# A third mixture of experts as 32 fixed blocks of 128 capacity rows, with its FFT and routing ahead and the last attention's chains behind

## The edit

The third mixture becomes sparse. Each expert owns 128 rows in DRAM, its capacity, so there are always 32 blocks and no table of blocks. For each batch four columns of slots are computed, and each column of each 128 tokens is scattered with one indirect DMA: 64 scatters of 144-number rows that carry the slots, weights and the token number. Eight groups of four blocks are loaded, run and sent back with 32 indirect DMAs, and each batch loads four rows for each token and adds them. The FFT and routing of all four batches stand in steps 32 to 71 of the second mixture's loop; that loop had 46 blocks and ends with them before the change. All four chains of the last attention stand behind the third mixture, four steps apart. The bits of core code:

```diff
+ROW2, CAP2, E2 = 144, 128, 32
+MIX2 = dict(add=(32, 34, 53, 56), mom4=(33, 36, 54, 57), ln4=(34, 37, 55, 58), halves=(35, 38, 55, 58), to=(36, 40, 56, 59),
+            mul=(37, 41, 57, 60), back=(38, 42, 58, 61), upd=(39, 43, 59, 62), mom5=(40, 44, 60, 63), ln5=(41, 45, 61, 64),
+            xt=(42, 46, 62, 65), logits=(43, 47, 63, 66), score=(44, 48, 64, 67), choose=(45, 49, 65, 68), cum=(46, 50, 66, 69),
+            slots=(47, 51, 67, 70))
+SCAT2 = [(48, 48, 49, 49, 50, 50, 51, 51, 52, 52, 52, 52, 53, 53, 53, 53),
+         (54, 54, 54, 55, 55, 55, 56, 56, 56, 57, 57, 57, 58, 58, 58, 58),
+         (67, 67, 67, 67, 68, 68, 68, 68, 69, 69, 69, 69, 70, 70, 70, 70), (71,) * 16]
...
+CH = dict(add=-1, mom6=0, scl6=1, xt6=2, scores=3, exp=4, norm=5, pt=6, ptc=7, val=7, up=8, scl7=9, xt7=10, logits=12, top=13,
+          choose=14, cum=16, slots=17, scatter=18)
+CH_STEP = 4
+CH_END = CH_STEP * (B - 1) + CH["scatter"] + 4
 def chain_at(n, step):
-    return CH_LATER.get((n, step), CH_BASE[n] + CH[step])
-def chain_at_pe(n, step):
-    g = chain_at(n, step)
-    return g - PE_LAG if n < 3 and g < SH_AT + PE_LAG else g
-SH_UP = {SH_AT + t: i for i, t in enumerate((0, 1, 2, 5, 9, 10, 14, 15, 18, 19, 20, 21))}
...
+            sp.wait_ge(q["f_upd"], past["f_upd"] + B)
+            for i in range(N_L3):
+                load_layer3(i)
+            sp.wait_ge(q["f_add"], past["f_add"] + B)
+            sp.wait_ge(d_scat2, S2_BASE + 16 * 16 * B)
+            for g in range(NG2):
+                src = s2[512 * g:512 * g + 512, :].rearrange("(e p) c -> p e c", p=128)
+                sp.dma_start(xe2[:, 4 * g:4 * g + 4, :], src).then_inc(d_xe2[g], 16)
+            sp.wait_ge(d_y2, Y2_BASE + 16 * E2)
             for b in range(B):
-                sp.wait_ge(d_wt2, WT2 + 16 * (b + 1))
-                for c in range(ROUTED[2]):
-                    w = b * ROUTED[2] + c
...
-                    pool.wait_ge(q["um_done"], k - CB[2] + 1)
-                    if c == 0:
-                        pool.sem_inc(q["h_done"], 1)
-                        return
-                    w = b * ROUTED[2] + c - 1
-                    pool.wait_ge(d_w1[w % 3], WB2[w % 3] + 32 * (w // 3 + 1))
-                    if w:
-                        pool.wait_ge(q["w_used"], w)
-                    pool.tensor_tensor(hb[:, k % 4, :], hb[:, k % 4, :], wsb[:, w % 3, :], ALU.mult).then_inc(q["w_used"], 1)
-                    pool.wait_ge(q["w_used"], w + 1)
-                    pool.sem_inc(q["h_done"], 1)
-                    return
...
+            def dispatch2(n, j):
+                k, i = divmod(j, 4)
+                if j == 0:
+                    pool.wait_ge(q["f_idx"], past["f_idx"] + n + 1)
+                    pool.wait_ge(q["f_ln5"], past["f_ln5"] + n + 1)
+                    pool.wait_ge(q["f_tok"], 1)
+                    if n == 0:
+                        pool.wait_ge(d_zero, 16 * (NZ + 2))
+                pool.indirect_dma_start(s2, bass.IndirectOffsetOnAxis(idx2[:, n, k, i:i + 1], 0), xs2[:, TB * n + k, :], None,
+                                        bounds_check=last_slot, oob_is_err=False).then_inc(d_scat2, 16)
+            def back2(e):
+                if e % 4 == 0:
+                    pool.wait_ge(q["f_ye"], past["f_ye"] + e // 4 + 1)
+                    pool.wait_ge(q["f_meta"], past["f_meta"] + e // 8 + 1)
+                pool.indirect_dma_start(y2, bass.IndirectOffsetOnAxis(idb2[:, e:e + 1], 0), xe2[:, e, 0:128], None,
+                                        bounds_check=last_row2, oob_is_err=False).then_inc(d_y2, 16)
+            def mix2(g):
...
+            def mix2(g):
+                if at2(g, "add", 0):
+                    pool.wait_ge(q["w_sb"], 1 + SPECTRA)
+                    pool.memset(xs2[:, :, 137:ROW2], 0.0)
+                    pool.tensor_copy(xs2[:, :, 136], tokid).then_inc(q["f_tok"], 1)
+                for n in range(B):
+                    if at2(g, "mom4", n):
+                        rsqrt2(4, n)
+                    if at2(g, "mom5", n):
+                        rsqrt2(5, n)
+                for n in range(B):
+                    for j in range(16):
+                        if g - LOOP1 == SCAT2[n][j]:
+                            dispatch2(n, j)
             def dispatch(n, j):
...
+                        if g == chain_at(n, "scatter") + j // 2:
+                            scatter(n, j)
...
+            def up2(g):
+                pe.wait_ge(q["f_xec"], past["f_xec"] + g + 1)
+                if g >= 2:
+                    pe.wait_ge(q["f_hm"], past["f_hm"] + g - 1)
+                else:
+                    pe.wait_ge(q["f_ssil"], past["f_ssil"] + B)
+                for i in range(4):
+                    c, h = divmod(4 * g + i, 2)
+                    last = mm(G[g % 2][:, 128 * i:128 * i + 128].rearrange("p (a n) -> p a n", a=2), xe2t[:, g % 2, 128 * i:128 * i + 128],
+                              w2x[:, c:c + 17:16, 64 * h:64 * h + 64], True, True)
+                last.then_inc(q["f_up"], 1)
...
+            def down2(g):
+                pe.wait_ge(q["f_htc"], past["f_htc"] + g + 1)
+                if g >= 1:
+                    pe.wait_ge(q["f_ye"], past["f_ye"] + g)
+                else:
+                    pe.wait_ge(q["f_smul"], past["f_smul"] + B)
+                for i in (0, 2, 1, 3):
+                    c, h = divmod(4 * g + i, 2)
+                    rows = slice(64 * h, 64 * h + 64)
+                    pair = slice(128 * (i // 2), 128 * (i // 2) + 128)
+                    last = mm((U[1], ACC)[h][:, pair], h2t[rows, g % 2, pair], w2x[rows, 32 + c, :], True, True)
...
+            def slots2(n):
+                m_, w_ = selm[:, :, 0:E2], wsel[:, :, 0:E2]
+                dve.wait_ge(q["cum_ps"], n + 1)
+                cum = TF[n % 2][:, 0:128].rearrange("p (k e) -> p k e", k=TB)
+                link(dve.scalar_tensor_tensor(m_, cum, CAP2 + 0.5, m_, ALU.is_lt, ALU.mult))
+                link(dve.tensor_tensor(v2, cum, base2.unsqueeze(1).broadcast_to([128, TB, E2]), ALU.add))
+                dve.sem_inc(free2(n), 1)
+                link(dve.tensor_tensor(v2, v2, m_, ALU.mult))
+                for t in range(TB):
+                    last = dve.max(t8[:, t, :], v2[:, t, :])
+                link(last)
+                picks = t8[:, :, 0:4]
+                dve.tensor_copy(xs2[:, TB * n:TB * n + TB, 128:132], picks)
+                dve.tensor_scalar(far2, picks, 0.5, float(SKIP), ALU.is_lt, ALU.mult)
+                link(dve.tensor_tensor(eq2, v2.unsqueeze(2).broadcast_to([128, TB, 4, E2]), picks.unsqueeze(3).broadcast_to([128, TB, 4, E2]),
+                                       ALU.is_equal))
+                dve.scalar_tensor_tensor(idx2[:, n, :, :], picks, -1.0, far2, ALU.add, ALU.add)
+                link(dve.tensor_tensor(eq2, eq2, w_.unsqueeze(2).broadcast_to([128, TB, 4, E2]), ALU.mult))
+                dve.tensor_reduce(xs2[:, TB * n:TB * n + TB, 132:136], eq2, AX, ALU.add).then_inc(q["f_idx"], 1)
+                dve.wait_ge(q["f_idx"], past["f_idx"] + n + 1)
...
+            def combine2(n):
+                dve.wait_ge(d_x[n], 48 + 64)
+                dve.wait_ge(q["f_xsh"], past["f_xsh"] + n + 1)
+                xb = x[:, TB * n:TB * n + TB, :].rearrange("p k d -> p (k d)")
+                for j in range(3):
+                    link(dve.tensor_tensor(xb, xb, y2_in[n][:, j, :], ALU.add))
+                dve.tensor_tensor(xb, xb, y2_in[n][:, 3, :], ALU.add).then_inc(q["f_x"], 1)
...
+                elif s == 5:
+                    for n in range(B + 1):
+                        if n < B:
+                            shared2_up(n)
+                        if n >= 1:
+                            shared2_down(n - 1)
+                    for u in range(NG2 + 3):
+                        if u < NG2:
+                            rows_t2(u)
+                        if 0 <= u - 1 < NG2:
+                            up2(u - 1)
+                        if 0 <= u - 2 < NG2:
+                            hidden_t2(u - 2)
+                        if 0 <= u - 3 < NG2:
+                            down2(u - 3)
                 else:
...
+                elif s == 5:
+                    for n in range(B + 1):
+                        if n < B:
+                            shared2_mult(n)
+                        if n >= 1:
+                            shared2_add(n - 1)
+                    owners2(0)
+                    for u in range(1, NG2 + 3):
+                        if 0 <= u - 1 < NG2:
+                            mult2(u - 1)
+                        if 0 <= u - 2 < NG2:
+                            hidden_rows2(u - 2)
+                        if 0 <= u - 3 < NG2:
+                            out2(u - 3)
+                        if u % 2 == 0 and u // 2 < NG2 // 2:
+                            owners2(u // 2)
+                    combine2(0)
```

More of the change, by code:

```diff
@@ L70 @@
 SPECTRA = 5
[L71 to L81, removed]
@@ new lines, with at2 @@
+END2 = 72
```

(211 more changed lines are left out.)

608 lines of the change are left out of this document (341 added, 267 removed).

## What the kernel has to compute

```python
x = x + tanh(g_xattn[2]) * irfft(rfft(layernorm(x)) * filter)     # per batch
X = layernorm(x).reshape(-1, 128)                                 # all 2048 tokens
scores = sigmoid(X @ gate_w.T)
_, idx = top_k(scores + bias, 4)
w = scores at idx, divided by their sum
pos = running count of the tokens that chose this expert          # over all batches
valid = pos < C                                                   # C = 2 * 512 * 4 // 32 = 128
h = silu(xe @ W1) * (xe @ W3)                                     # 32 experts, 64 hidden
ye = h @ W2
out = sum over the 4 choices of ye[eid, pos] * w * valid
out = out + silu(X @ sw1.T) * (X @ sw3.T) @ sw2.T
x = x + tanh(g_ffn[2]) * out
x = x + tanh(g_xattn[3]) * attention(layernorm(x), 32 context rows)
x = x + tanh(g_ffn[3]) * (shared(layernorm(x)) + the 2 chosen of 16 experts)
```

## Baseline

| what | before |
| --- | --- |
| time, median of 3 (lowest to highest) | 858.79 us (857.3 to 861.2) |
| span of the profiled execution | 847.9 us |
| busy: PE, DVE, ACT, POOL | 734.1, 540.4, 341.4, 390.3 us |
| hidden values times gate rows on POOL (L746) | 64 operations, 82.3 us |
| silu on ACT, layers 1 and 3 (L966) | 136 operations, 79.9 us |
| read and written in DRAM | 74.03 and 40.38 MB |

### Profiler output for the unedited kernel

The page is one execution under the profiler, slowest core; times in us unless marked ns, Lnnn a source line. Parts: engine busy times, 40 slices in busy tenths (PEclk is TensorE's granted clock), DMA queues, the critical chain, the costliest instruction groups (busy, mean ns, idle before and its releaser), DMA issues.

```text
span 847.9 us, 13657 instructions
## 1 busy us (share of the span) xinstructions
PE 734.1 (87%) x3849; PEld 536.0 (63%) x3855; DVE 540.4 (64%) x1781; ACT 341.4 (40%) x770; POOL 390.3 (46%) x381
## 2 busy tenths in 40 slices
PE   7889899998989678878987888798998977879995
PEld 3567677777767356657887886465755544646663
DVE  3477879696987378844432767867676643434564
ACT  0334354545455345426444344224343434213441
POOL 2000045455456344463763434645467772244772
PEclk8999999999999999968998999999999997898998
DMA  5022659594939711026688533333237630013325
GB/s 149 14 53 61 214 185 286 165 305 155 312 125 316 212 26 32 17 94 166 180 225 236 160 104 112 112 87 102 87 103 205 184 101 10 17 35 86 101 67 149
DMA packets 100010, 113.43 MB, mean 134 GB/s; under 512 B 22137, under 2 KB 71936, under 8 KB 99810
## 3 DMA queue, kind: packets, MB, share of 16 engines
q1 hardware_dynamic: 93536, 103.33, 42.4%
q0 software_dynamic: 5024, 8.54, 3.0%
q10 hardware_dynamic: 1378, 0.69, 0.3%
HBM read 74.03 MB, written 40.38 MB: 135 GB/s over the span
## 4 chain that ended last, share of the span: by engine, by line
PE 46%; DVE 28%; issue 8%; POOL 7%; DMA 5%; ACT 3%; SPq 2%; ACTq 0%; POOLq 0%; DVEq 0%
PE psum L1238 40%; DVE psum L2385 3%; POOL hb L746 2%; DVE hb L2387 2%; POOL s L814 2%; PE psum L1681 1%; DVE xn L1940 1%; DMA l_lo<-wd 1%; DVE hb L2378 1%; DVE mr L2038 1%; DVE const L1994 1%; DVE stats L1927 1%; POOL s L792 1%; DVE wk L1995 1%; POOL l_lo L780 1%
## 5 line engine op out<-in xcount | busy, mean ns | idle before, releaser
L1238 PE MATMUL psum<-xt_hi,wa_hi 128*128 128x512 f32 x272 | 127.0, 467 | 3.7 <-DVE hb L2387 3.0
L751 POOL TENSOR_TENSOR h_lo<-hb,h_hi 128x512 fp32r<-128x512 f32 x68 | 87.9, 1293 | 78.2 <-ACT h_hi L973 77.9
L819 POOL DMA_INDIRECT y<-xn x93 | 92.2, 991 | 64.6 <-DVE xn L2130 33.9
L1238 PE MATMUL psum<-xt_lo,wa_hi 128*128 128x512 f32 x272 | 109.0, 401 | 0.0
L966 ACT ACTIVATE hb<-psum 128x512 f32<-128x512 f32 x136 | 79.9, 591 | 57.8 <-PE psum L1238 56.7
L746 POOL TENSOR_TENSOR hb<-hb,wsb 128x512 f32<-128x512 f32 x64 | 82.3, 1286 | 39.9 <-DVE hb L2378 28.5
L1238 PE MATMUL psum<-hb,wa_hi 128*128 128x512 f32 x136 | 74.4, 629 | 12.3 <-POOLq L748 11.8
L723 POOL TENSOR_TENSOR rstd<-veps,neghalf 128x4 f32<-128x4 f32 x20 | 20.3, 1016 | 133.3 <-DVE veps L1932 132.9
L973 ACT ACTIVATE h_hi<-hb 128x512 fp32r<-128x512 f32 x68 | 42.9, 631 | 75.4 <-DVE hb L2387 51.4
L1238 PEld LDWEIGHTS psum<-xt_hi,wa_hi 128*128 128x128 f32 x272 | 52.7, 194 | 24.4 <-DVE hb L2387 5.9
L1238 PEld LDWEIGHTS psum<-xt_lo,wa_hi 128*128 128x128 f32 x272 | 52.6, 193 | 16.7 <-issue 7.7
(11 more groups left out here) (348 smaller groups left out, 1611.0 us busy)
## 6 DMA issues: line engine op xcount, KB each, us to landing
s<-l_lo SPq DMA_DIRECT2D x20, 1386.0 KB, 8.7
l_lo<-wd SPq DMA_DIRECT2D x128, 128.0 KB, 4.4
wsb<-wd SPq DMA_DIRECT2D x128, 128.0 KB, 3.0
l_hi<-in_pack SPq DMA_DIRECT2D x24, 322.0 KB, 3.3
l_lo<-in_pack SPq DMA_DIRECT2D x22, 322.0 KB, 3.5
xn<-s SPq DMA_DIRECT2D x93, 66.0 KB, 1.9
stage<-in_pack SPq DMA_DIRECT2D x13, 256.0 KB, 2.7
l_lo<-in_L_ffn_routed_w SPq DMA_DIRECT2D x12, 256.0 KB, 4.1
```

Source lines behind the costliest of these rows:

```text
L751: pool.tensor_tensor(h_lo[:, k % 3, :], hb[:, k % 4, :], h_hi[:, k % 3, :].bitcast(F32), ALU.subtract).then_inc(q["hlo_pool"], 1)
L819: pool.indirect_dma_start(y3, bass.IndirectOffsetOnAxis(xe3[:, j % XE, 128:129].bitcast(I32), 0), xe3[:, j % XE, 0:128], None, bounds_chec ...
L1238: return pe.matmul(o, l, r, start=start, stop=stop, skip_group_check=True)
```

## Measured

The kernel now needs 4.6% more time.

| what | before | after |
| --- | --- | --- |
| time, median of 4 (lowest to highest) | 858.04 us (857.0 to 861.2) | 900.09 us (895.29 to 910.57) |
| ratio to before, 95% interval | | 1.0461 [1.0396, 1.0527] |
| span of the profiled execution | 847.9 us | 897.4 us |
| busy: PE, DVE, ACT, POOL | 734.1, 540.4, 341.4, 390.3 us | 658.4, 511.0, 312.7, 403.5 us |

The change made the kernel 42 us slower. The ratio compares fast executions only; the longest one after, 910.57 us at a lower granted clock, is not in it. The profiled execution after took 899.18 us for a span of 897.4, and in every other execution on record time and span are 1.8 us apart as well. So the 11 us named ahead of the prediction are not such a distance: the execution profiled before was a short one, and the two profiles differ by 49.5 us where the medians differ by 42.

A forecast was written before the change was run, and what follows sets the result against it. Serial stretches were to set the time: addition 525, weights 570, scatters landed 614, returns landed 671, rows added 681, attention 761, then about 777 against 763, with the last 86 us unchanged. That is 10 to 14 us more: 869 us, range 845 to 890.

The forecast's parts named there:

- the length of the last attention's four chains: Last attention, first chain's moments to fourth's first scatter: 80 us, from 681 to 761 in profile time.
- the way to the scatters of batch 2: Second mixture's last rows to batch 2's scatters: first addition near 525, then 45 us, so 570.
- three whole ones: Before the change, the dense third mixture was said to hide the routing and three of the last attention's four chains.
- The first addition near 525: Second mixture's end: last rows issued at 517; landing, reloading and the routing mixed in put the first addition near 525.
- 45 us from there to the slots of batch 2: Addition to weights: 47 us between the blocks before, taken as 45 with less beside it and longer slot computation; 570.
- 32 scatters in 41 us, 14 us to fill the block pipeline, 32 returns in 41 us: Third mixture: GpSimd's issues at 1.27 us each way, with 2.3 us to land and pipeline filling, from 570 to 671.
- Reload and addition: After the third mixture's returns: reloading the first batch (5.7 us for the like load) and adding four rows gives 681.
- 80 us from the first chain's moments to the fourth's scatter: Last attention: one chain 40 us, fourth starting twelve steps later, 40 us added for sharing VectorE and GpSimd; 761.
- Eight more scatters, landing and the first row load: Between the last attention and the last mixture's blocks: these bring 761 to about 777, against 763 before.
- 86 us for the last mixture's blocks: Kernel's end: 86 us from the landed scatters to the end, expected not to change.
- The way to the other side: Both serial stretches near bare latency: four-batch attention 63 us not 80, 5 us less ahead, about 845; faster, chance 0.30.

## Review

### Why the direction was forecast and the size was not

The prediction said 869 us (845 to 890), slower with chance 0.58; the changed kernel took 900.09 against 858.04. The direction and its mechanism held, and the range failed, by two terms of the sum: most of all by the length of the last attention's four chains (28.5 us short), then by the way to the scatters of batch 2 (15.5 us short).

**The main cause.** The sparse third mixture puts GpSimd's issue of indirect DMAs on the path, with nothing beside it that could hide it. 32 scatters and 32 returns at 1.27 us stand back to back, 81 us in all. With 16 of each left out the kernel took 860.76 us, against 905.84 for the changed kernel and 857.44 for the one before: all but 3 us of the loss was gone, and 40.8 us of the gain stand in the two stretches that had lost their issues. That this comes near the loss doesn't make it the only price. The work around it is bare too: before, two of the last attention's chains and 14 of the 20 steps of a third ran under the dense mixture (not three whole ones, as I had taken it). With these 14 steps moved behind it, the dense loop shortened by only 2.9 us and the stretch behind it grew by 23.4; the kernel took 28.6 us more, of which 7.9 us show ahead of the loop, in work that the edit left alone.

Point by point, in the time of the profile:

- *The first addition near 525, as the second mixture's last rows are reloaded.* It came at 534.2. GpSimd had four of batch 0's scatters between its last returns, and a wait of 2.9 us for their slots: together 8 of the 11 us by which the last return was late (527.9 instead of 517).
- *45 us from there to the slots of batch 2.* It was 51.3 us, to 585.5. The small operation for its FFT waited on GpSimd behind batch 0's scatters; with 26 scatters moved behind such operations this part and the scatters behind it took 83.3 instead of 91.4 us.
- *32 scatters in 41 us, 14 us to fill the block pipeline, 32 returns in 41 us.* From the first scatter's issue to the last one's took 40.0 us, from there to the first return 15.0 with 2.1 of landing in it, and from the first return to the last 39.6. Reload and addition fit as well: the first chain's moments began 9.5 us after the last return had landed. They began at 691.9 against 681 forecast; 15.5 us were carried in from the first two points, and 4.6 were won back by small overestimates in these terms.
- *80 us from the first chain's moments to the fourth's scatter: one bare chain of 40 us and 40 for the sharing.* This is the step that failed, with 108.5 us. The first moments of the four batches stood 13.0, 17.3 and 19.0 us apart, where I had counted a little over 13; and the fourth chain, from its own first moments to its first scatter, took 59.2 us, not 40. An engine that runs in program order waits in a step for another batch's piece: VectorE took up batch 0's product with its values 5.9 us after it was done, behind a wait for batch 1's scores and the addition of batch 2's rows. So the chains' waits add up in part instead of covering each other. With the chains' pieces in fewer steps, the stretch from the first chain's power of -1/2 to the last scatter, 115.7 us, was 9.9 us shorter at the same half clock; with matmuls filling TensorE's waits it was 4.3 us shorter, and with both 12.8. That the rest of the 28.5 us has the same cause isn't shown.
- *Eight more scatters, landing and the first row load, counted as some 16 us.* They took 14.4, from 800.4 to 814.8.
- *86 us for the last mixture's blocks.* From 811.5 to the end, 85.9 us.
- *The way to the other side, both stretches near bare latency because TensorE is nearly free.* It failed for the reason just given: TensorE was free, but the engines wait for each other. TensorE's granted clock was low as well, 0.67 over the 108.5 us and 0.50 from 690 to 755, where the 40 us of one chain had been read at 0.88. But with waits filled and fewer steps it was 0.85 over the chains, and they still took 102.9 us. At 0.50 the 16 matmuls of an FFT pass took 3.79 instead of 2.05 us. The Trainium skill ("TensorE: Matmul & The Clock Gate", "HAM oscillation — how this bites in real kernels") describes such short bursts of matmuls between waits, each starting at the slow clock; the trace agrees with its 0.50. Filling the waits with matmuls gained 6.4 us in FFT and chains together. In the chains that is a lower bound, as the clock held there only in part and the fillers kept TensorE busy for 14.5 of 15 us at one place.

Filled waits, moved scatters and fewer steps at once gave 886.48 us against 905.84, still 29.0 us slower than before. So 19 us of the loss was placement at least. The 29 us left are an upper bound for what the sparse form itself costs here, since in that kernel 36 fillers ahead of batch 2's FFT held it up by 4.9 us.

### What to carry to other kernels

A dense stage that keeps one engine busy is also cover: price what runs under it as bare latency before taking it away, since here two thirds of one chain in the open cost 20.5 us in the stretches it touched. Count indirect DMAs times their issue interval as a serial term wherever nothing else is ready, and put an engine's short operations that others wait for ahead of a long run of issues. When several chains share in-order engines, don't add one latency and a share of the busy time; look at which piece each engine must wait for in each step. Fillers stand in the queue like real work, so they must end before the work behind them is ready.

### What the runs showed of the hardware

Indirect DMAs of 128 rows went out one in 1.27 us whether a row had 144 or 128 numbers, and those of the third mixture landed 2.1 to 2.3 us after issue. With matmuls filling the waits three of four FFT passes took 2.05 instead of 3.79 us, but in the chains 4 or 8 fillers a step left the granted clock between 0.56 and 0.78 over 45 us.
